# A product of zeros added to every second decay bank of a state-space mixer on one core

**Trace summary.** How to read it: one execution, slowest core, us unless ns; L and a number is a source line. 1 busy time by engine, 2 the same in 40 slices (tenths; PEclk the granted TensorE clock), 3 DMA queues, 4 the chain that set the end, 5 groups by cost and what they waited for, 6 DMA issues and landing times. The chain is left out here.

```text
span 2096.5 us, 66091 instructions
## 1 busy us (share of the span) xinstructions
PE 1877.6 (90%) x28312; PEld 1231.5 (59%) x28312; DVE 1290.0 (62%) x2641; ACT 954.2 (46%) x2582; POOL 654.2 (31%) x553
## 2 busy tenths in 40 slices
PE   8999899998689999999999999999999998566662
PEld 5444544444366766767667667676676666455551
DVE  6556561112678777777787777777877774554442
ACT  4444321111456565565555655656556563122222
POOL 3112006220013232332232323322323222168884
PEclk9978899999889999999999999999999999768887
DMA  7000225100100000000000000000000000457765
GB/s 140 9 1 2 92 110 149 58 18 4 54 14 14 13 24 14 14 23 14 23 14 24 14 13 24 14 13 24 14 13 24 3 13 3 146 125 161 158 122 103
DMA packets 72132, 95.00 MB, mean 45 GB/s; under 512 B 21346, under 2 KB 54482, under 8 KB 71794
## 3 DMA queue, kind: packets, MB, share of 16 engines
q1 hardware_dynamic: 58994, 73.27, 12.2%
q0 software_dynamic: 12288, 16.79, 4.8%
q10 hardware_dynamic: 560, 0.71, 0.1%
HBM read 76.83 MB, written 13.89 MB: 43 GB/s over the span
## 5 line engine op out<-in xcount | busy, mean ns | idle before, releaser
L1298 DVE SCALAR_TENSOR_TENSOR c_cv<-bank,c_cw,c_cv 128x510 f32<-128x510 f32 (+2 forms) x384 | 284.3, 741 | 17.0 <-ACT c_cv L1251 12.4
L1223 PE MATMUL bank<-XT,c_wq 128*128 128x512 f32 x512 | 250.6, 623 | 45.6 <-DVE c_cv L1298 45.5
L1625 POOL TENSOR_TENSOR R<-R,c_rp 128x512 f32<-128x512 f32 x64 | 81.4, 1271 | 475.5 <-ACT c_rp L1594 475.5
L1223 PEld LDWEIGHTS bank<-XT,c_wq 128*128 128x128 f32 x512 | 92.5, 196 | 134.0 <-issue 80.9
L845 PE MATMUL bank<-XT,b_wgu 128*128 128x512 f32 x384 | 168.8, 597 | 0.0
L1251 ACT ACTIVATE c_cv<-bank,c_cw 128x512 f32<-128x512 f32 x128 | 87.5, 684 | 145.2 <-PE bank L1223 145.2
L1615 POOL TENSOR_TENSOR c_ors<-c_om,c_pows 128x8 f32<-128x8 f32 x32 | 52.5, 1639 | 275.0 <-DVE c_om L1600 275.0
L955 DVE TENSOR_TENSOR b_hh<-b_sg,bank 128x512 f32<-128x512 f32 x48 | 33.0, 688 | 157.0 <-PE bank L845 149.3
L845 PEld LDWEIGHTS bank<-XT,b_wgu 128*128 128x128 f32 x384 | 73.3, 192 | 90.9 <-issue 90.9
L1567 PE MATMUL bank<-c_wo,c_gt 128*128 128x256 f32 x512 | 125.4, 389 | 1.3 <-DVE c_gt L1608 1.1
L1553 PE MATMUL bank<-XT,c_wz 128*128 128x512 f32 x256 | 120.9, 616 | 0.0
(11 more groups left out here) (344 smaller groups left out, 4168.6 us busy)
## 6 DMA issues: line engine op xcount, KB each, us to landing
d_wgu<-in_d_wgu SPq DMA_DIRECT2D x64, 192.0 KB, 2.6
c_wq<-in_c_wq SPq DMA_DIRECT2D x16, 512.0 KB, 3.7
b_wgu<-in_b_wgu SPq DMA_DIRECT2D x8, 768.0 KB, 10.8
b_cwb<-cw_t SPq DMA_DIRECT2D x32, 192.0 KB, 3.2
d_wd<-in_d_wd SPq DMA_DIRECT2D x64, 96.0 KB, 3.1
b_cwb<-cw_t SPq DMA_DIRECT2D x32, 128.0 KB, 3.0
c_wz<-in_c_wz SPq DMA_DIRECT2D x16, 256.0 KB, 2.8
c_wo<-in_c_wo SPq DMA_DIRECT2D x16, 256.0 KB, 3.9
```

The source lines that it names most:

```text
L1223: last = nc.tensor.matmul(b[:], wq[:, s, k, ct * P:(ct + 1) * P], mem.XT[:, k, p * 512:p * 512 + 512], start=k == 0, stop=k == KT - 1)
L1298: nc.vector.scalar_tensor_tensor(out=acc[:, :, back:], in0=src[:, :, 0:SEQ - back], scalar=cw[:, s, ct, w:w + 1], in1=acc[:, :, back:], op ...
L1625: nc.gpsimd.tensor_tensor(r, r, rp[:, n, :], ALU.add).then_inc(added, 1)
```

**Old kernel.**

| what | value |
| --- | --- |
| time, median of 3 runs | 2093.28 us (2080.61 to 2102.97) |
| the profiled execution: time, span | 2098.37 us, 2096.5 us |
| mean granted TensorE clock | 0.938 |
| busy over the span: TensorE, VectorE, ScalarE | 90%, 62%, 46% |

**Task.**

```python
dA_cum = jnp.cumsum(dA, axis=-1)
Lmat = jnp.exp(_segsum(dA))
Y_diag = jnp.einsum('bcthn,bcshn,bhcts,bcshp->bcthp', Ch, Bh, Lmat, x)
...
Y_off = jnp.einsum('bcthn,bchpn,bhct->bcthp', Ch, prev, jnp.exp(dA_cum))
return (Y_diag + Y_off).reshape(b, l, h, p)
```

**Patch.** In every odd group, between the decay's product and the four masks, one more product is added into the first 128 columns of the same bank: `mem.warm` (128x128 zeros, bf16, as the weights) with `mem.identb` (the 128x128 identity, bf16, as the moving tile). It adds zeros, 64 times in the loop.

```diff
                     nc.tensor.matmul(bank[at % A_RING][:], left[strip, cb, tile_of[s], :],
                                      right[strip, cb, tile_of[s], :, :].rearrange("p q t -> p (q t)"), start=True, stop=False)
+                    if at % 2:
+                        nc.tensor.matmul(bank[at % A_RING][:, 0:P], mem.warm[:], mem.identb[:], start=False, stop=False)
                     for x in diagonal:
                         last = nc.tensor.matmul(four(bank[at % A_RING][:])[x, :, x], mem.identb[x, x], blocked[x, :, x], start=False, stop=True)
                     last.then_inc(d_ready, 1)
```

**Predicted.** The prediction took TensorE and its clock to bound the mixer's loop. Between 2080 us (18 us less, 5 added) and 2089 us (9 less, 5 more) it chose 2086 us, range 2066 to 2106.

**Outcome.** Run time went up by 1.8%.

| | before | with the product |
| --- | --- | --- |
| median of 4 runs each | 2098.12 us (2080.61 to 2104.41) | 2132.39 us (2113.19 to 2148.12) |
| ratio, 95% interval | | 1.018 (1.0119 to 1.0241) |
| the profiled execution: time, span | 2098.37, 2096.5 us | 2148.12, 2146.3 us |
| mean granted TensorE clock of the profiled execution | 0.938 | 0.918 |
| first statistics of the layernorm behind the mixer | 237.5 us | 284.4 us |

The kernel is slower by 34 us (by the medians), outside the forecast range of 2066 to 2106 us. In the profiled executions 46.9 of 49.8 us are lost before the first layernorm begins; what follows takes the same time to within 3 us.

The account below looks back on a forecast made before the run.

Parts of the forecast that it names:

- Where the loop is bound: Mixer's loop: TensorE is busiest and its clock sets the pace, a group every 0.84 us at full, 1.35 at half clock.
- The product's price: Mixer's loop: 64 added products at 0.074 us each cost 4.7 us on TensorE, perhaps 8 us without overlap.
- hidden behind VectorE: Mixer's loop: where VectorE is nearly full, some of the added products' 4.7 us is hidden; no separate size given.
- A denser loop would hold the clock: Mixer's loop: a little more full-array work may hold the clock; if throughout, 18 us less, 5 added: 2080 us.
- half of the slow time going away: Mixer's loop: the milder case, 9 us less from the clock and 5 us more from the products: 2089 us.
- the prediction's price of the clock: Mixer's loop: 47 us at half clock would shrink to 29 us at full clock, 18 us less.
- The rival named: Mixer's loop: clock falls as before or earlier, products cost 9 us, an extra dip adds some: 2104 us; slower 0.07.
- The spread was read as noise: Whole kernel: the three times of before span 22 us by themselves, which the effect hardly exceeds.

**Why the prediction was wrong.**

**What made the kernel slower.** Two things, both in the mixer's loop. The 64 products themselves cost about 12 us: added to a loop whose clock stayed at 0.98, they made the mixer 12.5 us longer (250.2 us in place of 237.7). The rest of the 34 us, some 20 us, is TensorE's clock, which stayed at half (1.2 GHz) for more of the loop: 0.65 on average in place of 0.84 in the profiled executions, that is 148 us at half clock in place of 53. By the runs' own clocks, the change's four runs averaged 0.929 against 0.9415, and 0.0125 at 15 us for each 0.01 is 19 us. That the products lower the clock rests on more than these four runs: five kernels with products of 128 columns and no wider one averaged 0.931 over 20 runs, 0.010 below the 20 runs of before, with a standard error of about 0.0035.

**Where the loop is bound: right.** The prediction said that TensorE sets the pace and that its clock decides. Plain groups took 0.84 us at full and 1.35 at half clock in both traces, and in the profiled executions nearly the whole loss lies ahead of the first layernorm: what follows took 1861.9 us against 1859.0.

**The product's price: the term was too small by more than half.** The prediction took 0.074 us for a product from the row of such products standing one behind the other, 5 us in all, with 8 as an upper case. Here the product stands between one of 27 rows and four of 32x32, and the group grew from 0.84 to 1.00 us at full clock and from 1.35 to 1.56 at half. Its own columns are about 0.05 us of that, an estimate from the product with 512 columns, where 384 more columns cost another 0.16 us. Cut to the 27 rows of the product ahead of it, with the same 128 columns, it cost 0.06 us. So about 0.1 us of the 0.16 comes with the change of the array's shape: the weight loads of the 63 products recorded had 21.4 us of idle time ahead of them and did not start under the product in front, while the 62 on 27 rows had 0.0 us and did. Nor was any of the product's time hidden behind VectorE, as the prediction allowed: 64 of them made a loop at full clock 12.5 us longer, 0.195 us each. The Trainium skill, page "TensorEngine Tiling (Array Packing)", section "Key Properties", states that changing the tiling mode drains TensorE. By that rule a full product between two smaller shapes brings one more drain, and the 0.16 against 0.06 us agree.

**A denser loop would hold the clock: the step that failed.** The prediction argued that the loop is near a border, that full-array work would push it to the good side, and weighed that with half of the slow time going away. The loop can indeed run at either clock, but for this product the direction was wrong: the mean clock went down, to 0.929 from 0.9415, and in the traced loops to 0.65 from 0.84. (The fall at 120 us also came after 55 us at full clock, from 65 us on, and not 40.) With 512 columns in place of 128, at the same places and also of zeros, the clock was 1.00 in every stretch of 10 us from 70 to 230 us, and that kernel took 2099.16 us although its products cost 20 us. That also bears out the prediction's price of the clock, 18 us for all the slow time: the mixer ended at 237.7 us, as before (237.5), so the held clock was worth the 20 us of the products. With 128 columns in the traced execution of the change the clock fell at about 108 us and came back for less time than before. The time of the first fall sets the kernels apart in no clear order: 120 us before, and 108, 101, 148, 128 and 146 us in the five traced kernels with products of 128 columns and no wider one. The Trainium skill, page "TensorE: Matmul & The Clock Gate", section "What's actually happening", states that the clock has only two levels and is released by how busy TensorE was; the trace agrees on the two levels: windows of 1 us read 0.50 or 1.00 but for those in which it changes. But TensorE reads 10.00 of 10 us busy in slow and in full stretches alike, so the profile's busy time does not tell which of the two the clock will be.

**The rival named was the one that came.** The prediction's strongest way to the other side (the clock falls as before or earlier, the products partly at half clock, an extra dip) was given 2104 us, and slower a chance of 0.07. The mechanism is the measured one; its size was 28 us short: the products cost 12 us, not 9, and the falls cost about 20 us, where the estimate left 2. Another 5 us lie between the medians of before that the two start from (2093.28 and 2098.12 us). The range should have followed from the loop's span between its two clocks: 165 us of loop, 53 of them slow, leave 112 us that can still fall to half, and each of them then takes 1.35 / 0.84 = 1.6 us.

**The spread was read as noise.** The three times of before spanned 22 us and were taken as scatter that hides small effects. Most of it is the clock: over 20 runs of the kernel before, the time ran from 2070.25 us at a mean clock of 0.957 to 2136.21 us at 0.919. Ten runs of the kernel with 512 columns spanned only 21 us. How much of a run's clock is lost in this loop is known for the profiled executions alone; in those eight, what follows the mixer took 1852.5 to 1869.3 us, so a part of the spread lies outside the loop.

**What stays open.** Why 128 columns lower the clock isn't shown. It isn't the data: real numbers in place of zeros gave 2119.67 us and a ratio of 1.0146 (1.0052 to 1.024). It isn't the change of shape alone: the product on 27 rows, which costs only 0.06 us, had a mean clock of 0.925 over four runs (0.912 to 0.952) and a median of 2141.84 us. It isn't seen to grow with their number: in every group they gave a clock of 0.930, as in every second one (0.929). Nor is the size of the effect sharp: the same 64 products in the even groups had 0.938 and a ratio of 1.0126 (1.0029 to 1.0222), so part of the first 34 us is the luck of four runs. A width between 128 and 512 columns wasn't tried. What the traces do show is where the clock comes back: in this loop only at the project-out of a tile, its eight products with full 128x128 weights and 256 columns. All 16 returns between 70 us and the loop's last group, over the six traces whose clock fell there, lie within those products or at most 0.7 us behind them; 11 other project-outs at half clock brought no return. So in these traces every fall lasted at least to the next project-out, of which the loop has one in 16 groups.

**What to carry to other kernels.**

A product on TensorE that is added as filler is priced by what stands next to it: between products of other shapes, 128 columns cost 0.16 us, and 0.06 us in the shape of the product ahead. Where a loop runs at a clock that falls and comes back between identical groups, treat the clock as an outcome with its own spread: compare mean clocks over many runs, and forecast both ends. A filler can also win back its own time through the clock: here 64 products of 512 columns did in the loop, and those of 128 columns didn't. Even so the whole kernel stayed at 1.0067 (1.0021 to 1.0112) of before, no gain.

**What the runs showed of the hardware that was not expected.**

- A loop in which TensorE counts as busy throughout can run at either clock: in the kernel before, 119 products in the stretch from 110 us at 0.98, 84 in the next at 0.50. There, as in the five other traces in which the clock fell, it came back within the loop only at the project-out products (full 128x128 weights, fp32), seen in these rows of the kernel before: eight of them take 3.19 us from 185.31 us, against 1.99 us in the kernel after at full clock (from 96.28 us), and the windows around them read 0.50 until 187 us and 0.62 in the next us.

```profile
185.31 3.19 PE L433 MATMUL bank<-a_wout,a_gate 128*128 128x256 f32 x8
188.34 0.95 PE L435 MATMUL bank<-a_ones,a_cv 128*128 128x1 f32 x8
189.22 0.39 PE L406 MATMUL bank<-a_right,a_left 27*128 27x512 bf16 x1
```

```profile
186.00:187.00 1.00, 1.00 (x4) 0.82 (x3) 0.00 (x0) 0.00 (x0) 0.00 (x0) 0.50 0.00 0
187.00:188.00 1.00, 1.00 (x4) 0.80 (x4) 0.00 (x0) 0.00 (x0) 0.00 (x0) 0.62 0.00 0
```

- 64 products of 512 columns, 20 us of TensorE's time, left the end of the mixer where it was (237.7 against 237.5 us), paid for wholly by the clock in the traced execution.
- The same group of work takes 1.35 / 0.84 = 1.6 times as long at the half clock as at the full one, in one loop; and in the traced executions the loop's length differs by 47 us between two programs that differ by 12 us of work.
- A weight load of 27 rows started under a product of the same 27 rows (0.0 us idle ahead of 62 loads); one of 128 rows at the same place did not (21.4 us ahead of 63).
